# A loop over pairs of steps written out as straight code, in a kernel of cross attention and a mixture of experts

## The chip, the cores and the metric

The kernel runs on one core of a Trainium2 chip. The metric is the device time of one execution in microseconds (us), the median of several runs. A core has the engines PE (TensorE: matmuls, and PEld, its weight loads), DVE (VectorE), ACT (ScalarE), POOL (GpSimd) and SP (SyncE, which here only issues DMAs). Each has its own program and its own sequencer, which reads that program, computes registers, waits for semaphores and takes branches.

## The reference

The input x has 128 sequences of 64 tokens with 128 features, and the context has the same shape. All of it is float32:

```python
x = x + xattn(_layernorm(x), ctx, ctx, Wq, Wk, Wv)      # 16 heads of 8, relu(q), relu(k), relu(v), softmax over 64 keys
x = x + ffn(_layernorm(x), router_w, up_w, down_w)

def ffn(x):                                             # 8 experts, hidden size 512, the best 4 weigh
    weights, which = top_k(softmax(x @ router_w), 4);  weights = weights / sum(weights)
    y = [gelu(x @ up_w[e]) @ down_w[e] for e in range(8)]
    return sum(weights[k] * y[which[k]] for k in range(4))
```

All 8 experts are computed for all tokens. A matmul of exact float32 is made of three of a shorter float32: each operand is kept as a high part and a low part, and the products high by high, high by low and low by high are added.

## The kernel before

The 8192 tokens are cut into G = 16 groups of 512 tokens (4 pairs of sequences). The kernel is a software pipeline over these groups. `step(g, ...)` works on three of them at once: the experts of group g (`experts`), the second half of the attention, the second norm and the routing of group g + 1 (`back`), and the loads, the first norm and the projections of q, k and v of group g + 2 (`front`). A step has U = 32 slots, one for each of 8 experts times 4 chunks of the hidden size. Each slot has on PE three matmuls of 512 columns into `p_u` (up) and three into `p_y` (down, three slots behind, so those of a step's first three slots belong to the group before), and between them stand the smaller pieces of `front` and `back`, in an order written out by hand. Each engine runs `by_group` with functions of its own, so each engine goes through the same steps and slots in its own program. Only semaphores tie them together: they count up over the whole kernel, and `wait_ge(sem, count)` waits for a count that is worked out from g.

The steps are -2, -1 and 0 in straight code (the pipeline fills), then 1 to 12 in a loop of 6 iterations on each engine, with two steps in an iteration, and then 13, 14 and 15 in straight code (14 and 15 have no `front`, 15 no `back`). In the loop g is a value of a register, so a wait's count is computed by instructions of the sequencer (in the profile ALU_OP and FUSED_REGOPS; REGISTER_ALU and ISA in the listings below), and at the end of an iteration each engine's program has a compare-and-branch of line 286. In straight code g is a number, and the count stands in the instruction that waits. `begun(g)` answers whether g is past the first groups; it says yes for a register, and yes for all groups that steps 1 to 13 reach in the places that use it.

The lines of the profile that the text speaks of: 843 to 845 are the three matmuls of `three`, 849 the transposes of `turn`, 917 the scores, 567 the gelu of ACT into `h_full`, 820 and 489 the low part `h_lo` on DVE and POOL, 639 the first and second norm's last operation `xn`, 563 and 308 to 310 the counts of waits in `experts`, `high_done` and `low_done`.

Of the kernel before, what the change touches and what calls it, by code (L numbers as in the profile page):

```python
# [18 lines left out]
def build(nc, x, ctx_in, wq, wk, wv, router_w, up_w, down_w, out):  # L19
# [26 lines left out]
    G = NSEQ * SEQ // TOK  # L46
# [36 lines left out]
    with ExitStack() as stack:  # L83
# [185 lines left out]
        def by_group(eng, front, back, experts, drain):  # L269

            def step(g, odd, with_experts, with_back, with_front):
                for slot in range(U):
                    if with_experts:
                        experts(g, odd, slot)
                    if with_front:
                        front(g + 2, odd, slot)
                    if with_back:  # L280
                        back(g + 1, 1 - odd, slot, with_front)

            step(-2, 0, False, False, True)
            step(-1, 1, False, True, True)
            step(0, 0, True, True, True)
            with eng.Fori(0, (G - 4) // 2) as i:
                step(2 * i + 1, 1, True, True, True)
                step(2 * i + 2, 0, True, True, True)
            step(G - 3, 1, True, True, True)
            step(G - 2, 0, True, True, False)  # L290
            step(G - 1, 1, True, False, False)
            drain(G)
# [52 lines left out]
        def _(sp):  # L345
# [64 lines left out]
            def drain(g):  # L410
                store(g - 1)
                sp.wait_ge(stored, 16 * G)

            by_group(sp, front, back, experts, drain)

        @block.gpsimd
        def _(pool):
# [73 lines left out]
            def drain(g):  # L492
                add(g - 1, E - 2)
                add(g - 1, E - 1)

            by_group(pool, front, back, experts, drain)

        @block.scalar
        def _(act):  # L500
# [73 lines left out]
            def drain(g):  # L574
                spread_weight(g - 1, E - 1)

            by_group(act, front, back, experts, drain)

# [484 lines left out]
```

## Time and profile before

| | |
|---|---|
| median of 3 runs | 1233.53 us (1233.40, 1233.53 and 1236.88) |
| the profiled execution, its own time | 1236.63 us |
| its span, from the first to the last instruction | 1234.9 us |
| mean granted TensorE clock | 0.982 of full speed |
| PE, DVE busy | 1116.6 us (90%), 969.8 us (79%) |
| ACT, POOL busy | 691.0 us (56%), 695.5 us (56%) |

The profiled execution's own time is 1.7 us more than its span, and it lies 3.1 us above the median, next to the slowest of the three runs. Instructions of a sequencer (registers, branches, waits) are not counted as busy. "issue" as the reason of a wait means that the engine waited for nothing that the profile shows.

### The profile page before, as it was taken

The numbers are of one execution on the slowest core, as the hardware profiler recorded it, in microseconds if no ns is written. First come the engines' busy times: TensorE is split into PE (matmuls) and PEld (weight loads), VectorE is DVE, ScalarE is ACT, GpSimd is POOL, SyncE is SP. The second block draws the span as 40 slices with busy tenths as digits, with TensorE's granted clock in tenths as the row PEclk, the third lists the DMA queues.
The fourth block names the chain that finished last, engine by engine and source line by source line (L and its number), as shares of the span: only waits on it lengthen the run. The fifth ranks groups of instructions, "written<-read, shape, count | busy, mean of one in ns | idle before, by whom it ended". The sixth has DMA issues, their size and how long they took to land.

```text
span 1234.9 us, 21323 instructions
## 1 busy us (share of the span) xinstructions
PE 1116.6 (90%) x5987; PEld 916.6 (74%) x5987; DVE 969.8 (79%) x1945; ACT 691.0 (56%) x1109; POOL 695.5 (56%) x550
## 2 busy tenths in 40 slices
PE   2366999999899989999999998999989999999997
PEld 2355878778687877878778787877778787787875
DVE  6546787887878788787788878798887979878776
ACT  3123656565565656556565654666556565656564
POOL 4015484655648465574756546475654747566684
PEclk9978999999999999999899998999999999999999
DMA  8463533515053351706336170442506244240000
GB/s 200 54 60 35 62 34 50 54 24 81 3 68 37 51 55 20 81 4 70 37 42 62 17 87 3 59 45 39 67 9 72 26 58 46 37 50 10 1 10 9
DMA packets 132955, 56.42 MB, mean 46 GB/s; under 512 B 86224, under 2 KB 131664, under 8 KB 132816
## 3 DMA queue, kind: packets, MB, share of 16 engines
q1 hardware_dynamic: 132432, 54.23, 36.2%
q0 software_dynamic: 384, 0.53, 0.4%
q8 instruction: 64, 1.05, 0.4%
q14 instruction: 75, 0.61, 0.2%
HBM read 12.78 MB, written 4.19 MB: 14 GB/s over the span
## 4 chain that ended last, share of the span: by engine, by line
issue 32%; POOL 26%; PE 25%; DVE 8%; SPq 5%; DMA 1%; ACT 1%; POOLq 1%; DVEq 0%; ACTq 0%
POOL h_lo L489 10%; POOL acc L479 8%; POOL expert_p L469 6%; PE p_m L951 5%; SPq L327 4%; PE p_s L933 3%; PE p_u L843 2%; PE p_u L845 2%; PE p_u L844 2%; PE p_y L843 2%; PE p_y L845 2%; PE p_y L844 2%; POOL rstd L445 2%; DVE xn L639 2%; PE p_s L917 1%
## 5 line engine op out<-in xcount | busy, mean ns | idle before, releaser
L489 POOL TENSOR_TENSOR h_lo<-h_full,h_hi 128x512 fp32r<-128x512 f32 x256 | 342.6, 1344 | 333.2 <-DVE h_hi L817 314.2
L567 ACT ACTIVATE h_full<-p_u 128x512 f32<-128x512 f32 x512 | 306.9, 599 | 354.3 <-PE p_u L845 343.6
L820 DVE TENSOR_TENSOR h_lo<-h_full,h_hi 128x512 fp32r<-128x512 f32 x256 | 243.3, 956 | 46.5 <-ACT h_hi L572 41.8
L843 PE MATMUL p_u<-x_hi,up_hi 128*128 128x512 f32 x512 | 218.5, 427 | 9.4 <-issue 9.4
L843 PE MATMUL p_y<-h_hi,dn_hi 128*128 128x512 f32 x512 | 206.5, 403 | 10.2 <-DVE h_lo L820 9.2
L845 PE MATMUL p_u<-x_hi,up_lo 128*128 128x512 f32 x512 | 203.3, 397 | 0.0
L844 PE MATMUL p_u<-x_lo,up_hi 128*128 128x512 f32 x512 | 202.7, 396 | 0.0
L845 PE MATMUL p_y<-h_hi,dn_lo 128*128 128x512 f32 x512 | 202.4, 395 | 0.0
L844 PE MATMUL p_y<-h_lo,dn_hi 128*128 128x512 f32 x512 | 201.6, 394 | 0.0
L817 DVE CAST h_hi<-h_full 128x512 fp32r<-128x512 f32 x272 | 129.8, 482 | 26.9 <-ACT h_full L567 24.8
L572 ACT ACTIVATE h_hi<-p_u 128x512 fp32r<-128x512 f32 x240 | 142.5, 594 | 0.0
L479 POOL TENSOR_TENSOR acc<-acc,prod 128x512 f32<-128x512 f32 x96 | 136.5, 1422 | 9.3 <-DVE prod L795 9.3
L469 POOL TENSOR_TENSOR expert_p<-e_base,logits 128x8 f32<-128x8 f32 x64 | 116.2, 1833 | 35.4 <-DVE logits L746 35.4
L843 PEld LDWEIGHTS p_y<-h_hi,dn_hi 128*128 128x128 f32 x512 | 96.6, 189 | 44.6 <-issue 18.1
L951 PEld LDWEIGHTS p_m<-v_rows,probsT 128*128 128x128 f32 x1024 | 121.1, 193 | 4.0 <-issue 2.7
L951 PE MATMUL p_m<-v_rows,probsT 128*128 128x36 f32 x1024 | 121.4, 287 | 2.2 <-DVE att L704 2.2
L843 PEld LDWEIGHTS p_u<-x_hi,up_hi 128*128 128x128 f32 x512 | 97.8, 191 | 25.4 <-issue 11.5
L845 PEld LDWEIGHTS p_y<-h_hi,dn_lo 128*128 128x128 f32 x512 | 96.5, 188 | 23.7
L845 PEld LDWEIGHTS p_u<-x_hi,up_lo 128*128 128x128 f32 x512 | 96.9, 189 | 22.7
L844 PEld LDWEIGHTS p_y<-h_lo,dn_hi 128*128 128x128 f32 x512 | 96.7, 189 | 21.4
L917 PEld LDWEIGHTS p_s<-k_rows,q_rows 128*128 128x128 f32 x496 | 66.0, 202 | 57.9 <-issue 32.1
L844 PEld LDWEIGHTS p_u<-x_lo,up_hi 128*128 128x128 f32 x512 | 97.9, 191 | 13.3
(131 smaller groups left out, 1620.3 us busy)
## 6 DMA issues: line engine op xcount, KB each, us to landing
k_rows<-k_hi SPq DMA_DIRECT2D x128, 64.0 KB
k_rows<-k_lo SPq DMA_DIRECT2D x128, 64.0 KB
q_rows<-q_hi SPq DMA_DIRECT2D x124, 64.0 KB
q_rows<-q_lo SPq DMA_DIRECT2D x124, 64.0 KB
c_in<-in_ctx_dram SPq DMA_DIRECT2D x16, 256.0 KB, 8.8
x_in<-in_x_dram SPq DMA_DIRECT2D x16, 256.0 KB, 9.2
v_rows<-v_sb SPq DMA_DIRECT2D x64, 64.0 KB, 5.1
out_dram<-c_in SPq DMA_DIRECT2D x16, 256.0 KB, 7.8
```

The costliest lines, as they stand in the source:

```text
L469: nc.gpsimd.tensor_tensor(expert_p[:, r, :], e_base[:], logits[:, r, :], ALU.pow).then_inc(powers, 1)
L479: nc.gpsimd.tensor_tensor(acc[:], acc[:] if e >= 2 else prod[:, 0, :], prod[:, e % 2, :], ALU.add).then_inc(acc_ready, 1)
L489: nc.gpsimd.tensor_tensor(h_lo[:, slot % NH, :], h_full[:, slot % NH, :], f32(h_hi[:, slot % NH, :]), ALU.subtract).then_inc(h_lo_pool, 1)
L567: nc.scalar.activation(h_full[:, slot % NH, :], p_u[:, slot % 2, :], ACT.Gelu_apprx_tanh).then_inc(h_full_ready, 1)
L572: nc.scalar.activation(h_hi[:, slot % NH, :], p_u[:, slot % 2, :], ACT.Gelu_apprx_tanh).then_inc(h_hi_act, 1)
L817: nc.vector.tensor_copy(h_hi[:, slot % NH, :], h_full[:, slot % NH, :]).then_inc(h_hi_dve, 1)
L820: nc.vector.tensor_tensor(h_lo[:, slot % NH, :], h_full[:, slot % NH, :], f32(h_hi[:, slot % NH, :]), ALU.subtract).then_inc(h_lo_dve, 1)
L843: nc.tensor.matmul(out, lhs_hi, rhs_hi, start=start, stop=False)
L844: nc.tensor.matmul(out, lhs_hi, rhs_lo, start=False, stop=False)
L845: return nc.tensor.matmul(out, lhs_lo, rhs_hi, start=False, stop=stop)
L917: mm = nc.tensor.matmul(pair_bank(g, r)[:, j // 4, j % 4 * S * SEQ:(j % 4 + 1) * S * SEQ], q_rows[:, j, r, :], k_rows[:, j, :, r, :], star ...
L951: mm = nc.tensor.matmul(p_m[:, t * w:(t + 1) * w], probsT[:, r % 2, t, :], vr[:, :, :, t], start=True, stop=True)
```

## The change

The loop goes. Steps 1 to 13 are now all written out, with g as a number in each:

```diff
@@ -283,10 +283,8 @@
             step(-2, 0, False, False, True)
             step(-1, 1, False, True, True)
             step(0, 0, True, True, True)
-            with eng.Fori(0, (G - 4) // 2) as i:
-                step(2 * i + 1, 1, True, True, True)
-                step(2 * i + 2, 0, True, True, True)
-            step(G - 3, 1, True, True, True)
+            for g in range(1, G - 2):
+                step(g, g % 2, True, True, True)
             step(G - 2, 0, True, True, False)
             step(G - 1, 1, True, False, False)
             drain(G)
```

The engines' work and its order stay: the same matmuls, activations, DMAs and waits with the same counts, in the same slots. What differs is which instruction carries a wait, and that the register instructions and the branches are gone. The lines below line 286 move up by two.

PE at the end of the loop's body and behind it (the end of step 2i + 2; the rows behind the branch are the start of step 13), before:

```order
L844 MATMUL p_u<-x_lo,up_hi 128x512
L845 MATMUL p_u<-x_hi,up_lo 128x512
L978 REGISTER_ALU [waits h_lo_dve,h_hi_act]
L843 MATMUL p_y<-h_hi,dn_hi 128x512 [waits wb_ready]
L844 MATMUL p_y<-h_lo,dn_hi 128x512
L845 MATMUL p_y<-h_hi,dn_lo 128x512
L286 REGISTER_ALU
L286 COMPARE_AND_BRANCH
L843 MATMUL p_u<-x_hi,up_hi 128x512 [waits h_hi_act,x2_hi_ready,x2_lo_ready]
```

PE at the same place of the changed kernel, between any two of steps 0 to 13:

```order
L842 MATMUL p_u<-x_lo,up_hi 128x512
L843 MATMUL p_u<-x_hi,up_lo 128x512
L841 MATMUL p_y<-h_hi,dn_hi 128x512 [waits wb_ready,h_lo_dve,h_hi_act]
L842 MATMUL p_y<-h_lo,dn_hi 128x512
L843 MATMUL p_y<-h_hi,dn_lo 128x512
L841 MATMUL p_u<-x_hi,up_hi 128x512 [waits h_hi_act,x2_hi_ready,x2_lo_ready]
L842 MATMUL p_u<-x_lo,up_hi 128x512
```

No matmul has moved against another: the register instructions and the branch between them are gone, and the matmul has taken over the waits of the register instruction ahead of it.

ACT in the first slots of a step in the loop, before:

```order
L572 ACTIVATE h_hi<-p_u 128x512 [waits down_done]
L563 REGISTER_ALU
L310 REGISTER_ALU [waits up_done]
L567 ACTIVATE h_full<-p_u 128x512 [waits h_lo_dve]
L547 ISA
L550 REGISTER_ALU [waits wb_made]
L551 COPY wb<-p_y 128x512 [waits prod_ready]
L563 REGISTER_ALU
L310 REGISTER_ALU [waits up_done]
L567 ACTIVATE h_full<-p_u 128x512 [waits h_lo_dve]
```

ACT at the same place of the changed kernel:

```order
L565 ACTIVATE h_full<-p_u 128x512 [waits h_lo_dve,up_done]
L549 COPY wb<-p_y 128x512 [waits prod_ready,wb_made]
L565 ACTIVATE h_full<-p_u 128x512 [waits h_lo_dve,up_done]
L570 ACTIVATE h_hi<-p_u 128x512 [waits down_done]
```

ACT's own operations keep their order as well, and each wait now stands in the operation that needs it.

## Rows read from the trace of the kernel before

**Rows 1.** The page: span, PE and DVE busy (share), then the chain's shares.
```profile
span 1234.9 us, 21323 instructions
PE 1116.6 (90%) x5987; PEld 916.6 (74%) x5987; DVE 969.8 (79%) x1945; ACT 691.0 (56%) x1109; POOL 695.5 (56%) x550
...
issue 32%; POOL 26%; PE 25%; DVE 8%; SPq 5%; DMA 1%; ACT 1%; POOLq 1%; DVEq 0%; ACTq 0%
```

**Rows 2.** Windows: steps 1 to 13, cut where PE starts each.
```profile
core 0: us, PE busy (x) PEld busy (x) DVE busy (x) ACT busy (x) POOL busy (x), PEclk, DMA share, GB/s
...
169.15:240.31 71.16, 68.40 (x376) 56.14 (x375) 58.77 (x121) 42.71 (x70) 42.69 (x34) 1.00 0.40 45
240.31:313.28 72.97, 68.52 (x375) 55.96 (x374) 60.69 (x124) 42.80 (x70) 44.64 (x35) 1.00 0.32 45
313.28:384.64 71.36, 68.22 (x374) 56.45 (x375) 57.15 (x118) 42.60 (x69) 40.74 (x33) 1.00 0.41 46
384.64:457.85 73.21, 68.50 (x375) 55.96 (x374) 60.96 (x124) 42.82 (x70) 44.91 (x36) 1.00 0.41 44
457.85:529.14 71.29, 68.26 (x375) 56.50 (x375) 57.92 (x118) 42.61 (x69) 40.34 (x32) 1.00 0.41 46
529.14:602.08 72.94, 68.52 (x376) 55.98 (x374) 60.66 (x124) 42.81 (x70) 44.60 (x35) 1.00 0.39 45
602.08:675.47 73.39, 71.31 (x374) 58.94 (x375) 58.03 (x118) 42.59 (x69) 40.62 (x33) 0.95 0.39 45
675.47:748.49 73.02, 68.52 (x375) 55.97 (x374) 60.75 (x124) 42.81 (x70) 44.71 (x35) 1.00 0.35 45
748.49:822.04 73.55, 71.20 (x374) 58.90 (x375) 57.77 (x118) 42.59 (x69) 40.56 (x33) 0.95 0.39 45
822.04:895.02 72.98, 68.51 (x376) 55.97 (x374) 60.70 (x124) 42.82 (x70) 44.67 (x35) 1.00 0.36 45
895.02:967.44 72.42, 68.48 (x375) 56.40 (x375) 57.31 (x118) 42.61 (x69) 40.69 (x33) 1.00 0.40 45
967.44:1038.41 70.97, 68.34 (x375) 56.13 (x374) 58.72 (x121) 42.70 (x70) 42.63 (x34) 1.00 0.42 45
1038.41:1109.58 71.17, 68.33 (x375) 56.14 (x374) 58.67 (x121) 42.70 (x70) 42.73 (x34) 1.00 0.31 38
```

**Rows 3.** Line 286's branches by engine: ns min/median/max, first and last start.
```profile
L286 PEldq COMPARE_BRANCH  x6: 83/3440/3658, 309.4 to 1036.6; - x6
...
L286 ACTq COMPARE_BRANCH  x6: 40/45/45, 310.9 to 1038.0; - x6
...
L286 DVEq COMPARE_BRANCH  x6: 55/63/63, 315.8 to 1043.5; - x6
```

**Rows 4.** Timeline of PE at the first back edge: start, us, what, [idle before].
```profile
311.05 0.40 PE L845 MATMUL p_y<-h_hi,dn_lo 128*128 128x512 f32 x1
313.29 0.49 PE L843 MATMUL p_u<-x_hi,up_hi 128*128 128x512 f32 x1 [1.84 <-issue]
```

**Rows 5.** Windows around the third back edge, columns as in Rows 2.
```profile
598.00:603.10 5.10, 3.30 (x14) 2.36 (x13) 5.03 (x9) 1.80 (x4) 5.10 (x4) 1.00 0.04 10
603.20:610.00 6.80, 6.80 (x22) 5.64 (x21) 3.50 (x8) 2.22 (x4) 1.66 (x2) 0.50 0.02 5
```

**Rows 6.** PE's waits in step 12 (967.44:1038.41): us, times, longest.
```profile
PE p_t L849 <- DVE xn L639: 1.8, 1, 1.8
PE p_y L843 <- DVE h_lo L820: 0.5, 1, 0.5
```

**Rows 7.** PE's waits in step 13 (1038.41:1109.58).
```profile
PE p_y L843 <- DVE h_lo L820: 0.6, 1, 0.6
```

**Rows 8.** PE's waits in step 11 (895.02:967.44), the one on the scores.
```profile
PE p_s L917 <- DVE probs L718: 1.0, 1, 1.0
PE p_s L917 <- issue: 0.5, 1, 0.5
```

**Rows 9.** Register instructions of line 563 on ACT: ns min/median/max.
```profile
L563 ACTq ALU_OP  x372: 35/35/38, 170.2 to 1036.5; - x186
```

**Rows 10.** DMA queues: packets, MB, share of 16 engines.
```profile
q8 instruction: 64, 1.05, 0.4%
```

## The prediction

> **What bounds the kernel now.** I read the page first. PE is busy for 90% of the span and DVE for 79% [rows 1], so PE sets the pace, if it is kept supplied. The chain that ended last puts 32% down to "issue" and 26% to POOL [rows 1]. That does not say what a step waits for, since the chain hops between engines that run almost level. So I cut the span at the places where PE starts each step. The cut gives a table by step, and in this trace it is an experiment already made: step 13 is straight code with constant counts, and it does the same work as steps 1 to 12, which are in the loop.
>
> The table [rows 2] has four kinds of steps. Steps 1, 12 and 13 take 71.16, 70.97 and 71.17 us. No taken branch lies at their start, nor at their end. Steps 2, 4, 6, 8 and 10, at whose end the loop goes back, take 72.94 to 73.21 us. Steps 3 and 5, which follow such a branch, take 71.36 and 71.29 us, nearly the undisturbed length. Steps 7, 9 and 11 also follow one and take 73.39, 73.55 and 72.42 us; in steps 7 and 9 the granted clock is 0.95 instead of 1.00.
>
> PE is busy for 68.3 to 68.5 us in all steps at full clock, so the differences are idle time of PE. In step 12 that is 70.97 less 68.34, so 2.6 us, and the two longest waits are for `xn` and `h_lo` of DVE, 1.8 and 0.5 us [rows 6]. Step 13 has the same, with 0.6 us at `h_lo` [rows 7]. The even steps have something else at their end: the branch.
>
> **The branch, the largest term.** PE's compare-and-branch took 3.44 us in the median and 3.66 us at most; the shortest, 0.083 us, is the one that is not taken (the last of six, at 1036.6). On ACT and DVE the same branch takes 0.045 and 0.063 us [rows 3]. PE runs on for a while with matmuls that were already handed to it: the first back edge begins at 309.4, the last matmul of them ends at 311.05 + 0.40 = 311.45, and the next starts at 313.29, after 1.84 us idle "for issue" [rows 3, 4]. So of some 3.5 us about 1.8 us is exposed.
>
> One rule is to be weighed here. The Trainium skill (Advanced Engine Details and Errata, Control Flow Timing) gives a compare-and-branch some 108 ns; by that the five taken branches would be worth 0.5 us and the kernel would stay where it is, at 1236.1 us. PE's row has 3.44 us for the taken ones and 0.083 us for the other, so for PE the measurement decides. The skill's page Runtime: NRT & Kernel Launch (Instruction fetch mechanics) says that a taken branch to a target that is no longer in the instruction memory has to fetch it before it can go on; PE's two kinds of branch fit that, and the rows of ACT and DVE show no stall.
>
> **What the steps give.** The changed kernel has steps 1 to 13 all in the form of step 13. I take its 71.17 us for each, and not the 70.97 us of step 12, because step 13 is the form that all get. Thirteen of them are 925.2 us. The thirteen rows as they are sum to 940.4 us (169.15 to 1109.58) [rows 2]. The difference is 15.2 us, and it is made of:
> - steps 2, 4, 6, 8 and 10: 365.1 us against 5 x 71.17 = 355.9, so 9.3 us, 1.85 us each, which is the idle time at the branch [rows 4];
> - steps 7 and 9: 146.9 against 142.3, so 4.6 us. Right after the third back edge, in which PE was busy for 3.30 of 5.10 us, the clock was granted at 0.50 (1.2 GHz, not 2.4) for the next 6.80 us [rows 5]. In step 9 the share of 0.95 is the same again [rows 2]. The fall follows a stall each time, though the other three stalls bring none;
> - steps 3, 5 and 11: 215.1 against 213.5, so 1.6 us, of which 1.25 us in step 11, which waits for `probs` and for issue ahead of the scores by 1.0 and 0.5 us [rows 8]: a late consequence of the stall, I take it, because steps 12 and 13 have neither at that length;
> - steps 1 and 12: 142.1 against 142.3, a loss of 0.2 us.
>
> All else lies outside these steps and stays. The profiled execution has 1236.63 us, so the sum is 1236.63 - 15.2 = **1221.4 us**. The median of the runs is 3.1 us lower, at 1233.53, and one of them is at 1236.88. I read that spread as a different number of clock falls and late steps among the executions (4.6 and 1.25 us in this one). The changed kernel has neither, so 1221.4 is also what I expect of its median: 1.0% less than 1233.53.
>
> **The register instructions, costed at nothing.** ACT's line 563 alone computes 372 / 12 = 31 counts a step at 35 ns, 1.1 us [rows 9]; PE and DVE have theirs. They are covered by the queue of work ahead of a sequencer that waits more than it computes: ACT is busy for 42.7 of 71 us [rows 2]. If that cover were missing, 1.1 us a step would come off by the change, 13 us over the 12 steps, and that is the upper bound of this gain. The lower bound is a small loss: step 13, without a register instruction on PE, is 0.20 us longer than step 12 [rows 2]. I take that loss, 13 times (it is in the 71.17), because it is the nearest row; with 70.97 the sum would be 17.8 us and the time 1218.8 us. The waits that now stand in the operations are as many as in step 13, so they need no term of their own. DVE has 71.17 - 58.67 = 12.5 us of slack in a step, so an engine that becomes the bound is not in sight.
>
> **The rivals.**
> - *The clock falls all the same.* Then the 4.6 us of steps 7 and 9 stay: 1226.0 us. For it: PE still waits 1.8 us in every step for `xn` [rows 6], about as long as the 1.84 us of the stall. Against: steps 1, 2, 12 and 13 hold that same wait and a clock of 1.00.
> - *The registers were on the path.* Then each step is shorter by up to 1.1 us, and the time about 1221.4 - 13 = 1208 us. For it: "issue" is 32% of the chain [rows 1]. Against: step 13 is not shorter.
> - *The branch's stall only took the place of another wait.* PE would wait for DVE or POOL where it now waits for the branch, and the time would stay at 1233.5 to 1236.6 us. This is also the case in which the change doesn't do what it says. Against: steps 1, 12 and 13 have no such wait. The Trainium skill's 108 ns for a branch (Advanced Engine Details and Errata, Control Flow Timing) would have this outcome too.
> - *Straight code is fetched late.* This one is slower. Queue 8 carries instructions in 64 packets [rows 10], one in 19.3 us or 3.7 a step, and I take it for PE's. If such a fetch were late as at the branch, it would expose 1.84 us. The steps have 48 of them: nine late ones cost 16.6 us and give 1238 us, from there on slower than before; all 48 give 1310 us. For it: with the loop gone every block is read for the first time. Against: step 13 is such code, holds some four fetches, and waits only as step 12 does [rows 6, 7].
>
> **How the numbers follow.** My chances: the forecast 0.73, the clock that falls all the same 0.10, the registers 0.05, no change 0.07, late fetches 0.05. A difference of 0.3%, 3.7 us, is about what a measurement of this kernel can tell from none. The first three are faster by more than that, so faster has 0.88, the same 0.07 and slower 0.05. The range goes from 1216 us (the 1218.8 us of steps of 70.97, less most of the 3.1 us by which the median lies under the profiled execution, in case that is not the stalls' doing) to 1227 us (the clock that still falls, at 1226.0, and 1 us for the late fetch or two). It leaves out the last three cases, 0.17.
>
> **What the changed profile would show.** No row of line 286 has a branch. Steps 1 to 13, cut as here, all take 71.0 to 71.3 us, at a clock of 1.00, with PE busy for 68.3 us, and no PE wait for issue at a step's start. ACT has no ALU_OP on its lines. I'd be wrong in the size of the branch term if waits for `xn` or `h_lo` grew beyond 1.8 and 0.6 us, because then the stall had hidden a lateness of DVE or POOL that adds up over straight steps. I'd be wrong about the clock if a step at 0.95 remained, and about the registers if the steps fell under 70.9 us. I'd be wrong in sign if "issue" appeared in the middle of steps.

## The result, and the profile after

The changed kernel took 1222.33 us in the median of 6 runs (1217.77 to 1225.53). The kernel before took 1236.47 us in the median of its 6 (1233.40 to 1243.27). The ratio is 0.9896, with a 95% interval from 0.9861 to 0.9931. It is faster by 1.0%, in the range, and 0.9 us from the 1221.4 us forecast. The profiled execution took 1222.19 us, at a span of 1220.4 us.

First the page of the changed kernel: the span and the engines' busy times, the chain's shares, and the queue that [rows 10] showed.

```profile
span 1220.4 us, 18709 instructions
PE 1113.3 (91%) x5987; PEld 913.3 (75%) x5987; DVE 963.8 (79%) x1945; ACT 691.0 (57%) x1109; POOL 696.3 (57%) x550
...
q8 instruction: 50, 0.82, 0.3%
...
PE 47%; DVE 26%; POOL 9%; issue 8%; SPq 5%; ACT 2%; DMA 1%; DVEq 0%; POOLq 0%; ACTq 0%
```

The engines' own work is that of [rows 1] to within a few microseconds. 2614 instructions are gone, all of them of the sequencers. Queue 8 moves 50 packets of instructions in place of 64, so straight code is not fetched more than the loop was. That queue is PE's: it moves 64 packets where PE alone keeps the loop, and 50 where all but PE do. In the kernel below that has the register instructions and no branch it moves 53, so 3 of the 14 packets are the register instructions' and 11 go with the branches.

The chain has 8% "issue" in place of 32%, but that is not the gain. The kernel with the registers and no branch gains all and keeps its 31%; the one with the loop on PE alone gains next to nothing and has 8%:

```profile
issue 31%; PE 27%; POOL 26%; DVE 9%; SPq 3%; ACT 1%; POOLq 1%; DMA 1%; DVEq 0%; ACTq 0%
PE 54%; DVE 23%; issue 8%; SPq 6%; POOL 6%; ACT 2%; DMA 1%; DVEq 0%; POOLq 0%; ACTq 0%
```

Now the steps, cut where PE starts each, with the columns of [rows 2]. These are steps 1, 2, 12 and 13, and then the sum over all thirteen.

```profile
170.28:241.42 71.14, 68.41 (x376) 56.16 (x374) 58.57 (x121) 42.70 (x70) 42.73 (x34) 1.00 0.40 45
241.42:312.52 71.10, 68.37 (x376) 56.16 (x375) 58.60 (x121) 42.70 (x70) 42.73 (x34) 1.00 0.38 45
...
952.58:1023.66 71.08, 68.34 (x375) 56.15 (x374) 58.58 (x121) 42.71 (x70) 42.71 (x34) 1.00 0.34 45
1023.66:1094.76 71.10, 68.37 (x375) 56.14 (x374) 58.59 (x121) 42.70 (x70) 42.72 (x34) 1.00 0.29 38
sum 924.48, PE 889.05 PEld 729.99 DVE 761.68 ACT 555.06 POOL 555.48; mean PE 68.39 PEld 56.15 DVE 58.59 ACT 42.70 POOL 42.73
```

All thirteen lie between 71.08 and 71.14 us, at a clock of 1.00. They sum to 924.5 us against 940.4 us before, so the steps gave 16.0 us. The span fell by 14.5 us only, because step 1 starts at 170.28 and not at 169.15, and what follows step 13 took 125.6 us in place of 125.3.

PE's waits in step 2 (241.42 to 312.52): total us, times, longest.

```profile
PE p_t L847 <- DVE xn L637: 1.8, 1, 1.8
PE p_y L841 <- DVE h_lo L818: 0.6, 1, 0.6
PE p_s L915 <- DVE probs L716: 0.2, 1, 0.2
```

They are those of [rows 6, 7]. Nothing at the steps' ends has taken the place of the branch. In the whole span PE waits for "issue" once, for 0.3 us, so no fetch of the straight code held it up.

### The profile page after: what moved, and what is told of

Read it like the earlier page. It is cut to its first block, busy times and chain, and to the rows that moved or that the text cites. A ratio compares the mean times of both kernels' runs of the same rounds, so it can differ in the third digit from the quotient of the medians.

```text
span 1220.4 us, 18709 instructions
## 1 busy us (share of the span) xinstructions
PE 1113.3 (91%) x5987; PEld 913.3 (75%) x5987; DVE 963.8 (79%) x1945; ACT 691.0 (57%) x1109; POOL 696.3 (57%) x550
## 4 chain that ended last, share of the span: by engine, by line
PE 47%; DVE 26%; POOL 9%; issue 8%; SPq 5%; ACT 2%; DMA 1%; DVEq 0%; POOLq 0%; ACTq 0%
PE p_m L949 8%; POOL h_lo L487 6%; DVE h_lo L818 6%; PE p_u L841 5%; PE p_y L841 4%; PE p_s L931 4%; PE p_u L843 4%; PE p_u L842 4%; SPq L325 4%; PE p_y L843 4%; PE p_y L842 4%; DVE prod L793 3%; DVE row_max L712 3%; DVE h_hi L815 3%; DVE xn L637 2%
## 5 line engine op out<-in xcount | busy, mean ns | idle before, releaser
L818 DVE TENSOR_TENSOR h_lo<-h_full,h_hi 128x512 fp32r<-128x512 f32 x256 | 240.7, 946 | 51.0 <-ACT h_hi L570 47.5
```

The lines of the kernel that those rows point to most:

```text
L818: nc.vector.tensor_tensor(h_lo[:, slot % NH, :], h_full[:, slot % NH, :], f32(h_hi[:, slot % NH, :]), ALU.subtract).then_inc(h_lo_dve, 1)
```

## The experiments

The time of one kernel varies by 10 to 17 us between executions, so the steps are the finer measure. The table has, for the profiled execution of each kernel, the sum of steps 1 to 13, and the time from the start of step 1 to the end of the span (span less start). The start itself follows behind it, and the ratio of the timed runs.

| kernel | steps 1 to 13 | step 1 to the end | start of step 1 | ratio to before (95%) |
|---|---|---|---|---|
| before | 940.4 | 1065.7 | 169.2 | 1 |
| changed | 924.5 | 1050.1 | 170.3 | 0.9896 (0.9861 to 0.9931) |
| loop on PE alone | 937.7 | 1063.4 | 171.7 | 0.998 (0.9949 to 1.0011) |
| loop on all but PE | 940.4 | 1065.6 | 172.3 | 1.0031 (1.0003 to 1.0059) |
| registers, no branch | 923.5 | 1049.2 | 165.3 | 0.988 (0.9819 to 0.9942) |
| hint on PE | 939.3 | 1065.0 | 172.5 | 1.0006 (0.9978 to 1.0033) |
| hint on PE, ACT, DVE | 936.6 | 1061.8 | 169.4 | 0.9991 (0.9963 to 1.0019) |
| hint on PE, DVE | 939.1 | 1065.4 | 171.0 | 1.0 (0.997 to 1.0031) |
| hint on DVE | 948.3 | 1073.5 | 172.1 | 1.0116 (1.0074 to 1.0157) |
| four steps in the loop | 928.6 | 1053.9 | 175.5 | 0.9939 (0.9912 to 0.9967) |
| straight on PE and DVE | 925.1 | 1050.8 | 175.7 | 0.9896 (0.982 to 0.9972) |
| loop on DVE alone | 940.3 | 1066.0 | 175.3 | 1.0016 (0.9984 to 1.0049) |
| one slot later | 917.3 | 1043.1 | 174.6 | 0.9804 (0.9721 to 0.9886) |

**The loop on PE alone, and on all but PE.** The first of the two, against the changed kernel:

```diff
-            for g in range(1, G - 2):
-                step(g, g % 2, True, True, True)
+            if eng.engine == mybir.EngineType.PE:
+                with eng.Fori(0, (G - 4) // 2) as i:
+                    step(2 * i + 1, 1, True, True, True)
+                    step(2 * i + 2, 0, True, True, True)
+                step(G - 3, 1, True, True, True)
+            else:
+                for g in range(1, G - 2):
+                    step(g, g % 2, True, True, True)
```

> Only PE keeps the loop and its register counts; ACT, DVE, POOL and SP get the straight code. Theory A (PE's taken branch stalls for some 3.4 us, of which 1.85 us is exposed, and the late steps and clock falls follow from it): nothing is gained. Ratio to the kernel before 1.00 (0.996 to 1.004), even steps 72.9 to 73.2 us, PE's branch 3.4 us. Rival B (the register instructions and branches of the other engines are what cost): all or most of the gain is here, ratio 0.989 and steps of 71.1 us.

The ratio is 0.998 and the branches take 3.3 to 3.7 us. The even steps up to step 10 end with them and take 73.0 to 73.3 us. This is as theory A had it. The second kernel has `!=` for `==`.

> The reverse: PE has straight code with constant counts, and the four other engines keep the loop and the register counts. Theory A: the whole gain, ratio 0.989 (0.985 to 0.993), steps 1 to 13 at 71.0 to 71.2 us, clock 1.00 in all of them. Rival B: ratio 1.00 and steps of 72 us and more.

Here theory A fell. PE has no branch, and nothing is gained: 940.4 us for the steps, as before. Steps 3, 5, 7, 9 and 11 take 74.1 to 74.7 us. Neither B nor A is right, since each half of the change alone gives nothing or next to nothing.

**The counts from registers, without a branch.**

```diff
+            count = nc.alloc_registers(f"count_{nc.next_id()}", engines=[eng.engine])
+            nc.regs_mov(count, 0)
-            with eng.Fori(0, (G - 4) // 2) as i:
+            for k in range((G - 4) // 2):
+                i = nc.snap(count, min_val=0, max_val=(G - 4) // 2 - 1)
                 step(2 * i + 1, 1, True, True, True)
                 step(2 * i + 2, 0, True, True, True)
+                nc.regs_alu(count, count, 1, op=ALU.add)
```

> Steps 1 to 12 are straight code on all engines, without a branch, but their counts are still computed from a register as in the loop. Theory A: the whole gain, ratio 0.989, steps of 70.9 to 71.2 us; if the loss of 0.2 us between steps 12 and 13 of the kernel before is one of the constant counts, steps 2 to 12 here take 70.97 us and not 71.1. Rival C (the register instructions lie on the path): ratio 0.995 to 1.00, steps of 72 us.

The whole gain is there, 923.5 us for the steps. These are steps 1, 2, 11 and 12 of that kernel:

```profile
165.29:236.42 71.13, 68.40 (x376) 56.13 (x374) 58.77 (x121) 42.65 (x70) 42.64 (x34) 1.00 0.40 46
236.42:307.38 70.96, 68.34 (x376) 56.15 (x374) 58.68 (x121) 42.67 (x70) 42.60 (x34) 1.00 0.34 46
...
875.57:946.69 71.12, 68.35 (x375) 56.19 (x374) 58.75 (x121) 42.67 (x70) 42.60 (x34) 1.00 0.28 46
946.69:1017.64 70.95, 68.31 (x376) 56.19 (x374) 58.67 (x121) 42.67 (x70) 42.60 (x34) 1.00 0.35 46
```

They alternate between 71.1 and 70.95, a mean of 71.03 us against 71.11 with constant counts. So the constants cost 0.08 us a step, 1 us in all, and the register instructions, [rows 9] among them, are free. The taken branches carry the whole effect; whether all engines' or some, this kernel doesn't say.

**The hint on PE.** One instruction names the branch at the top of each iteration:

```diff
-            with eng.Fori(0, (G - 4) // 2) as i:
+            with nc.Fori(0, (G - 4) // 2, engines=[eng.engine], hint_back_edge=eng.engine == mybir.EngineType.PE) as i:
```

PE's branches of that kernel (ns min/median/max, first and last start) and its queue 8, then its steps 2 and 3, and one of PE's waits in step 3:

```profile
L286 PEldq COMPARE_BRANCH  x6: 80/221/249, 312.7 to 1038.7; - x6
```

```profile
q8 instruction: 19, 0.31, 0.1%
```

```profile
243.57:314.52 70.95, 68.36 (x375) 56.16 (x374) 58.69 (x121) 42.70 (x70) 42.59 (x34) 1.00 0.29 46
314.52:388.59 74.07, 69.69 (x375) 57.39 (x374) 59.80 (x121) 42.59 (x70) 42.48 (x34) 0.98 0.39 43
```

```profile
PE p_s L917 <- DVE probs L718: 3.1, 1, 3.1
```

The stall of 3.4 us is gone: 0.22 us. It was a fetch, since queue 8 now moves 19 packets in place of 64, and none between 288 and 1041 us: with the hint, PE keeps the body of the loop from one iteration to the next, and without it the body is loaded anew behind each taken branch. Rival D falls with that. Step 2, which had the stall, takes 70.95 us. But step 3 now takes 74.07, and the sum is what it was. PE waits there 3.1 us for `probs` of DVE.

**What is behind it on DVE.** The answer lies in the trace of the kernel before. This view has line 286 on DVE alone, from 315.7 to 319 (ns, first and last start):

```profile
L286 DVEq COMPARE_BRANCH  x1: 63/63/63, 315.8 to 315.8; - x1
L286 DVEq FUSED_REGOPS  x1: 85/85/85, 318.6 to 318.6; - x1
```

The same on ACT and on POOL, at the same back edge:

```profile
L286 ACTq COMPARE_BRANCH  x1: 45/45/45, 310.9 to 310.9; - x1
L286 ACTq FUSED_REGOPS  x1: 68/68/68, 313.4 to 313.4; - x1
```

```profile
L286 POOLq COMPARE_BRANCH  x1: 50/50/50, 306.9 to 306.9; - x1
L286 POOLq FUSED_REGOPS  x1: 59/59/59, 307.2 to 307.2; - x1
```

DVE's branch is over in 0.063 us, but the first instruction of the body starts 2.8 us behind it. On ACT the gap is 2.5 us, on POOL 0.3 us. On PE the stall is inside the branch's row, on DVE and ACT it is behind it. I had read the branch's own duration, and only PE's showed anything.

This gave theory E: three engines stall, side by side. PE's stall delays its own next step by 1.8 us and more, and DVE, which was level with PE, uses that time to get through its branch early. So DVE's stall is covered by PE's. Take PE's away, and DVE's shows. The starts agree: in the kernel before DVE reaches its branch 2.5 us behind PE's first matmul of step 3 (315.8 against 313.29), and with the hint on PE 5.1 us behind it (319.6 against 314.52).

**The loop on DVE alone.**

> The reverse: only DVE keeps the loop and its register counts. Theory E: DVE's stall of 2.8 us is no longer covered by PE's and shows in full, as PE's wait for the scores' shift (probs) 11 us into each of steps 3, 5, 7, 9 and 11: these take 74.0 to 74.8 us and the others 71.0 to 71.2; ratio 0.999 to 1.006. Rival H (the loop's cost needs several engines in the loop together): ratio 0.989.

Line 287 on DVE at the first back edge of that kernel, then the timeline of DVE behind it, and PE's waits in step 3 (317.56 to 392.04):

```profile
L287 DVEq COMPARE_BRANCH  x1: 63/63/63, 322.6 to 322.6; - x1
L287 DVEq FUSED_REGOPS  x1: 85/85/85, 325.5 to 325.5; - x1
```

```profile
322.65 0.18 DVE L787 TENSOR_TENSOR w_split<-w_norm,w_round 128x32 f32<-128x32 f32 x1
325.72 1.23 DVE L718 TENSOR_REDUCE row_max<-p_s 128x16 f32<-128x1024 f32 x1 [2.88 <-ACT h_full L571]
```

```profile
PE p_s L921 <- DVE probs L722: 3.1, 1, 3.1
PE p_y L847 <- DVE h_lo L824: 0.5, 1, 0.5
```

Its steps 2, 3 and 5:

```profile
246.56:317.56 71.00, 68.33 (x376) 56.16 (x375) 58.76 (x121) 42.71 (x70) 42.69 (x34) 1.00 0.40 46
317.56:392.04 74.48, 70.77 (x375) 58.97 (x374) 58.15 (x121) 42.69 (x70) 42.62 (x34) 0.95 0.39 44
...
463.04:537.20 74.16, 69.60 (x375) 57.37 (x374) 59.76 (x121) 42.70 (x70) 42.57 (x34) 0.98 0.34 44
```

One engine in the loop costs as much as all five: 940.3 us for the steps. DVE's 2.9 us idle is late for the scores' shift, and PE waits 3.1 us for it. (The view puts the idle time down to `h_full` of ACT, since that semaphore came last; the row of line 287 says what it was.) H is out. The clock of each step behind a back edge is at 0.95 or 0.98.

**Straight code on PE and DVE alone.** ACT, POOL and SP keep the loop.

> Straight code on PE and DVE alone; ACT, POOL and SP keep the loop and their register counts. Theory E: PE's and DVE's stalls at the back edge cover each other, so both have to go and it is enough that both go, while ACT's 2.5 us is covered by the two slots between PE and ACT. The whole gain: steps 1 to 13 at 70.9 to 71.2 us, ratio 0.989 (0.985 to 0.993). Rival G (all three have to go): ratio 0.994 or more, with waits for ACT at the back edges.

The whole gain, 925.1 us and 0.9896. Two of its steps, 10 and 11, the latter behind a back edge of ACT:

```profile
816.03:887.15 71.12, 68.39 (x375) 56.17 (x374) 58.51 (x121) 42.67 (x70) 42.65 (x34) 1.00 0.34 45
887.15:958.51 71.36, 68.44 (x375) 56.14 (x374) 58.77 (x121) 42.55 (x70) 42.71 (x34) 1.00 0.42 46
```

ACT's stall is covered but for 0.25 us at the most. G is out. With the three kernels, the part of theory E on PE and DVE stands: loop on PE alone, nothing gained to speak of; on DVE alone, nothing; on neither, all.

**The hint on three engines, on PE and DVE, and on DVE.**

> The kernel before, with the instruction that names the loop's branch ahead of time on PE, ACT and DVE. Theory E, formed on the four runs so far: three engines stall at the back edge, not one. PE's stall lies in its branch (3.4 us), those of ACT and DVE behind it (the branch is over in 0.05 us, but the sequencer's next instruction starts 2.5 and 2.8 us later), and they lie beside each other, so that taking one away only shows the next. It expects the whole gain here: steps 1 to 12 at 70.9 to 71.2 us, clock 1.00, ratio 0.988 (0.984 to 0.992). Rival F (a loop on DVE costs 3 us an iteration by something else than the fetch of its branch's target, its registers or the drain of its queue): steps of 74 us and ratio 1.00, as in the loop with the hint on PE alone.

The ratio missed: 0.9991. First line 287 on DVE at the first back edge (the second row is the hint at the top of the next iteration):

```profile
L287 DVEq COMPARE_BRANCH  x1: 90/90/90, 316.9 to 316.9; - x1
L287 DVEq BRANCH_PREFETCH_HINT  x1: 39/39/39, 317.5 to 317.5; - x1
```

The gap behind DVE's branch is 0.5 us with the hint, and 2.8 us without; ACT's falls in the same way from 2.5 us to 0.2 us. So these two were the loading of the target too. The instructions of DVE, ACT, POOL and SP come by queue 14: it moves 45 packets where PE alone keeps the loop, 75 before, 46 here, and 71 in the next kernel, whose ACT has no hint. So DVE's hint hides most of its stall, but spares only 4 packets. Steps 2, 3, 12 and 13 of that kernel show both parts of the miss:

```profile
240.86:311.83 70.97, 68.36 (x375) 56.16 (x374) 58.70 (x121) 42.67 (x70) 42.60 (x34) 1.00 0.29 45
311.83:383.80 71.97, 68.37 (x376) 56.15 (x375) 59.70 (x121) 42.67 (x70) 42.53 (x34) 1.00 0.40 44
...
955.40:1026.37 70.97, 68.32 (x375) 56.17 (x374) 58.73 (x121) 42.68 (x70) 42.64 (x34) 1.00 0.41 45
1026.37:1105.99 79.62, 72.12 (x376) 59.34 (x374) 57.38 (x121) 42.18 (x69) 42.91 (x34) 0.94 0.25 34
```

Within the loop it holds: steps 1 to 12 take 857.0 us (169.38 to 1026.37) against 869.3 us before (967.44 + 70.97 less 169.15), at a clock of 1.00. Each step behind a back edge keeps an extra 0.9 us. But step 13, behind the loop, takes 79.62 us. DVE at that place:

```profile
1065.55 0.69 DVE L796 TENSOR_TENSOR prod<-p_y,wb 128x512 f32<-128x512 f32 x1
1072.73 0.43 DVE L818 CAST h_hi<-h_full 128x512 fp32r<-128x512 f32 x1 [6.49 <-issue]
```

It sits idle for 6.5 us for nothing that the profile shows, in straight code, and that undoes 8.5 of the 12.3 us. This happens in all three kernels with the hint on DVE and in none without it, each time 77 rows of DVE's program behind its last branch. In all three, queue 14 moves one packet there that it doesn't before, 3.7 to 3.8 us behind the stall's end (1076.4 us here). That speaks for the loading of instructions, but how the two hang together is open.

> As with the hint on three engines, but ACT's branch is left without it. Theory E: ACT's stall of 2.5 us stays. Where ACT and DVE both kept their loop, PE had no wait over 0.3 us ahead of the one for DVE, so ACT's stall should be covered almost whole by the two slots that PE is ahead: at most 0.5 us a back edge, ratio 0.988 to 0.991. If instead it took the place of DVE's, each back edge would cost 1.5 to 2.5 us, ratio 0.994 to 0.998.

Steps 3 to 11 are those of the kernel ahead (70.96 to 72.07 us), so ACT's stall cost nothing, as E had it; step 13 takes 81.96 us, and the ratio missed again.

> The hint on DVE alone; PE's branch keeps its 3.4 us. Theory E: as in the loop on PE alone, even steps 72.9 to 73.2 us, a clock fall or none after them, ratio 0.996 to 1.001. Rival F, or a theory in which DVE's stall is the only one that counts: ratio 0.989.

PE's stall is back and the even steps take 72.9 to 73.5 us, as E had it; step 13 takes 79.25 us, 8.1 of the 11.5 us by which the median is above that of the kernel before. F is out, since the hint did take all but 0.9 us of DVE's 3 us away in the loops of the two kernels ahead. Why DVE starves some 35 us behind its last branch is open.

**Four steps in the loop.**

```diff
-            with eng.Fori(0, (G - 4) // 2) as i:
-                step(2 * i + 1, 1, True, True, True)
-                step(2 * i + 2, 0, True, True, True)
+            with eng.Fori(0, (G - 4) // 4) as i:
+                for k in range(1, 5):
+                    step(4 * i + k, k % 2, True, True, True)
```

> The loop on all engines with four steps in the body and three iterations: two taken branches in place of five. Theory E (the cost is paid per taken branch, whatever the body's length): steps 5 and 9 or their neighbours are long by 2 us together with what follows, all others 70.9 to 71.2; three fifths of the gain, ratio 0.993 (0.989 to 0.997). If the register counts or the loop as such cost: ratio 1.00.

Its steps 3, 4, 5 and 6, the first back edge at the end of step 4:

```profile
317.62:388.59 70.97, 68.35 (x375) 56.14 (x374) 58.70 (x121) 42.71 (x70) 42.63 (x34) 1.00 0.38 45
388.59:461.88 73.29, 68.52 (x375) 55.94 (x374) 61.00 (x125) 42.81 (x70) 44.96 (x36) 1.00 0.29 45
461.88:533.63 71.75, 69.67 (x374) 57.63 (x375) 56.55 (x118) 42.59 (x69) 40.27 (x32) 0.98 0.40 46
533.63:604.61 70.98, 68.35 (x376) 56.16 (x374) 58.72 (x121) 42.70 (x70) 42.64 (x34) 1.00 0.41 45
```

Two back edges cost 928.6 - 923.5 = 5.1 us, 2.6 us each, against the registers' kernel, which has none; five cost 940.4 - 923.5 = 16.9 us, 3.4 us each. The cost goes by taken branches, as far as the clock allows: it fell behind one of the two here, for a shorter time (step 5 at 0.98), and behind two of the five before.

**Short loops on PE.** Behind the last work of the changed kernel:

```diff
             by_group(pe, front, back, experts, drain)
+            for n in (16, 96, 160, 224, 320, 640):
+                with pe.Fori(0, 4) as i:
+                    for t in range(n):
+                        nc.tensor.transpose(p_s[:, t % 2, 0:P], ident[:], ident[:])
```

> The changed kernel, with six small loops on PE behind its last work, of 4 iterations each, whose bodies are 16, 96, 160, 224, 320 and 640 transposes of the identity into a bank that nobody reads any more (it adds their time, some 620 us, and is not compared in time). If PE's 3.4 us is the fetch of a target that its instruction memory no longer holds, the taken branches of the short bodies take 0.1 us or less and those of the long ones 3 us or more, with a step between two of the sizes. If a taken branch costs that by itself, all 18 take 3.4 us.

All branches of it, and then those of the body with 640 transposes (from 1640 on):

```profile
L1038 PEldq COMPARE_BRANCH  x24: 76/208/239, 1221.1 to 1855.1; - x24
```

```profile
L1038 PEldq COMPARE_BRANCH  x4: 76/208/208, 1645.5 to 1855.1; - x4
```

A taken branch by itself takes 0.21 us on PE, and one that isn't taken 0.08 us. The step between two sizes that I expected isn't among these: the longest body has 1280 instructions (640 weight loads and as many matmuls) and is not loaded anew. The kernel's loop has some 1740 in its two steps (989 rows of the weight loads and the sequencer, and 750 matmuls). Without the hint it is loaded anew each time, and with it not, so its length alone does not keep it from being held.

**One slot later.** `TURN_X` of the changed kernel is 8 for 7, to see whether the largest wait left in a step can go.

> The changed kernel with the transposes of the first norm one slot later (slot 8 for slot 7), to see what is left in a step. PE's wait of 1.8 us for xn at 17.9 us into each step should shrink to under 0.3 us, for steps of 69.3 to 69.7 us and a ratio of 0.970 to 0.976 to the kernel before. If the projection of k two slots later then waits for the transposed x instead, steps stay at 71 us and the ratio at 0.989.

Neither came: steps of 70.56 us, between the two, and a ratio of 0.9804. PE's waits in step 3 (315.70 to 386.28):

```profile
PE p_s L915 <- DVE probs L716: 1.1, 2, 0.9
PE p_y L841 <- DVE h_lo L818: 0.6, 1, 0.6
PE p_t L847 <- DVE xn L637: 0.4, 1, 0.4
```

The wait for `xn` fell from 1.8 to 0.4 us and one of 0.9 us for `probs`, the next thing that DVE owes PE, came up. That is 7.2 us less over 13 steps than the changed kernel, and the fastest of all, 1219.25 us against 1239.4 us of the kernel before measured beside it. The interval of its ratio overlaps that of the changed kernel, so only the step table, of one execution each, says that it is faster than that one.

## Why the prediction was right, and where its working was not

- **Step 13 as the measure of the new steps.** Right: 71.17 us forecast, 71.11 us measured in the mean, 925.2 against 924.5 us in sum.
- **The sum.** 15.2 us forecast. The steps gave 16.0 us, the profiled executions differ by 14.4 us, and the medians by 14.1 us. That the time came within 0.9 us of the forecast is in part luck: the steps gave 0.8 us more than was summed, and step 1 happened to start 1.1 us later.
- **The branch as PE's term.** This is the step that failed. "The rows of ACT and DVE show no stall" was wrong, and so was the price of 1.85 us for PE's stall alone: with only PE's stall away the kernel gains nothing (1.0006 and 1.0031), with only DVE's kept (1.0016) it loses as much as with all. The rival that another wait would take the place of the branch's, given 0.07, is what each half of the change does. The 9.3 us of the even steps is what PE's stall costs while it hides DVE's. The sum came out since the change takes away every branch together, and since step 13 had been measured whole.
- **The branch rules.** The Trainium skill's page Runtime: NRT & Kernel Launch (Instruction fetch mechanics) says of any engine that a taken branch to a target no longer held waits for its fetch. The rows agree on PE (3.4 us), ACT (2.5 us) and DVE (2.8 us), each of them gone or nearly gone with the hint. POOL shows 0.3 us, with 139 rows in its body and with 275 in the loop of four steps; the bodies of ACT and DVE have 327 and 457. The 108 ns of the Trainium skill's Advanced Engine Details and Errata (Control Flow Timing) for a compare-and-branch stands against 0.21 us (taken, target held) and 0.08 us (not taken) on PE.
- **The clock.** Right: 1.00 in all steps. The falls follow PE's idle time at the back edge: two of five where PE sat idle for 1.8 to 2.1 us, five of five with the loop on DVE alone, where it waited 3.1 us. The length of a gap doesn't decide alone: in the kernel before the longest of the five, 2.07 us, brought no fall and one of 1.80 us did.
- **Steps 3, 5 and 11.** No row like them is left. Taking step 11's 1.25 us as the stall's consequence fits the runs: where neither PE nor DVE has a branch, all steps lie between 70.9 and 71.4 us (70.5 to 70.6 with one slot later). The kernel before suggests which stall: DVE reaches its branch 3.7 us behind PE's first matmul of step 11 (898.7 against 895.02) and 2.5 us behind that of step 3, so in step 11 less of its 2.8 us lies under PE's stall, and PE waits 1.0 us for `probs`. That was not tried by itself.
- **The registers.** Costed at a loss of 0.2 us a step; it is 0.08 us (71.11 against 71.03).
- **The slack of DVE.** "An engine that becomes the bound is not in sight" was argued from 12.5 us a step. It came true for the change, but not for its halves: what counted was the slack at the step's start, where DVE is level with PE, and there it is none.
- **The spread of the runs.** Wrong. I put it down to clock falls and late steps, and expected a changed kernel without them. It varies nearly as much, by 7.8 us against 9.9, and its two slowest executions (1225.42 and 1225.53 us) have the highest granted clocks, 0.999 and 0.998, its fastest 0.991. The profiled one has no falls in its steps. In the thirteen rows of the table the start of step 1 goes from 165.3 to 175.7 us, while the time behind it repeats for kernels of the same steps (1050.1 and 1050.8; 1065.0, 1065.6, 1065.7 and 1066.0). So much of the spread seems to be made ahead of step 1, as far as one execution of each kernel can say. What makes it there is open.

## What to carry to other kernels

A cost that several engines pay at the same point can't be priced by one engine's rows: take the stall of each, and ask which shows when the longest is gone. Don't read the gain from the chain's share of "issue", which went from 32% to 8% with half of the change that gained next to nothing. Read a branch by when the next instruction starts, not by its own duration. And where a program has the same work once in a loop and once in straight code, its steps, cut at one engine, already measure the change.

## What the runs showed of the hardware

A taken branch whose target had to be fetched took 3.3 to 3.9 us on PE, some 2.5 us on ACT and 2.8 us on DVE; with the target held it took 0.21 us on PE. Without a hint PE held a loop of 1280 instructions, and loaded one of some 1740 anew each time. An instruction that names the branch ahead let PE hold that one as well (19 packets of instructions in place of 64) and brought its branch down to 0.22 us, with no other cost seen. On DVE the same instruction left 0.9 us at each back edge, and a stall of 6.5 us appeared in the code behind the loop.
